# GpSimd forms every fourth channel's scan input from deltas spread by DMA

## The edit

For e = 3, 7, ..., 59 (the last channel of every row but the last) GpSimd instead of VectorE makes `dbx`. Its delta comes from SBUF: ScalarE copies the rows of delta of the last group (32 partitions x 1024) out of PSUM, one DMA stores them in DRAM, and for each row two DMAs read one 4 KB row back, each to 64 partitions (256 KB), into one of three `delta_wide` tiles. GpSimd does `added(j)` ahead of the product of channel 4j. TensorE still spreads the deltas of these channels for ScalarE's exp, which now waits for that spread. TensorE's sum over a row's products moves: the first half after the spread of the next row's last channel, the second half after the spread of the channel behind that. The store stands ahead of the twelve `stack` DMAs in SyncE's order, the reads behind them.

```diff
+        WIDE = 3
+        delta_dram = nc.dram_tensor("delta_scratch", (HALVES, PER, SEQ), f32, kind="Internal").ap()
...
+        delta_rows = region("ssm", SEQ)
+        delta_wide = [region("ssm", SEQ) for _ in range(WIDE)]
...
             return ps[:, i * BANK:(i + n) * BANK]
 
         SLOTS = 3
+
+        def on_pool(e):
+
+            return e % GROUPS == GROUPS - 1 and e < DI - 1
+
+        def on_dve_upto(e):
+            return sum(not on_pool(i) for i in range(e + 1))
 
         def slot(e):
 
...
+        rows_ready, rows_stored, pool_dbx_ready = sem("rows_ready"), sem("rows_stored"), sem("pool_dbx_ready")
+        wide_in = [sem(f"wide_in{b}") for b in range(WIDE)]
...
 
 
 
+            sp.wait_ge(rows_ready, 1)
+            last = GROUPS - 1
+            sp.dma_start(delta_dram.rearrange("b j n -> (b j) n"), delta_rows[32 * last:32 * last + 32, :])\
+              .then_inc(rows_stored, 16)
+
             for p, groups in ((0, (0, 1)), (1, (0, 1)), (2, (0, 1)), (0, (2,)), (1, (2,)), (2, (2,)),
                               (0, (3,)), (1, (3,)), (2, (3,))):
                 sp.wait_ge(part_ready[p], 2)
...
                     sp.dma_start(stack[32 * p:32 * p + 32, g * SEQ:(g + 1) * SEQ],
                                  pieces[p][32 * g:32 * g + 32, :]).then_inc(stack_in[g], 16)
 
+            sp.wait_ge(rows_stored, 16)
+            for j in range(PER - 1):
+                if j >= WIDE:
+
+                    sp.wait_ge(pool_dbx_ready, j - WIDE + 1)
+                for half in range(HALVES):
+                    sp.dma_start(delta_wide[j % WIDE][DI * half:DI * half + DI, :],
+                                 delta_dram[half, j:j + 1, :].broadcast_to([DI, SEQ])).then_inc(wide_in[j % WIDE], 16)
 
             regs = control_registers(sp, "sp")
             steps_done, _, _ = counters(sp, "sp")
...
                 pool_e.wait_ge(scanned, e + 1)
                 return prod[GROUPS * (j % 2) + g], state[e % GROUPS]
 
+            def added(j):
+                e = GROUPS * j + GROUPS - 1
+                pool_e.wait_ge(wide_in[j % WIDE], 16 * HALVES * (j // WIDE + 1))
+                if j:
+
+                    pool_e.wait_ge(scanned, e - GROUPS + 1)
+                pool_e.tensor_tensor(dbx[e % GROUPS], bx, delta_wide[j % WIDE], ALU.mult).then_inc(pool_dbx_ready, 1)
+
+            pool_e.wait_ge(bx_ready, 1)
             for e in range(DI - 2):
+                j, g = divmod(e, GROUPS)
+                if g == 0 and j < PER - 1:
+                    added(j)
                 to, of = product(e)
                 pool_e.tensor_tensor(to, of, cn, ALU.mult).then_inc(prod_ready, 1)
             to, of = product(DI - 2)
...
                 act.wait_ge(part_rest, c + 1)
                 act.activation(pieces[1][:, column_half(c)], rest[:, column_half(c)], ACT.Copy)\
                    .then_inc(part_ready[1], 1)
+            act.wait_ge(delta_done, 2)
+            rows = slice(32 * (GROUPS - 1), 32 * GROUPS)
+            act.activation(delta_rows[rows, :], bank(2, 2)[rows, :], ACT.Copy).then_inc(rows_ready, 1)
             act.wait_ge(c_done, 2)
             act.activation(cn, bank(4, 2), ACT.Copy).then_inc(c_ready, 1)
 
...
             for e in range(DI):
                 j, g = divmod(e, GROUPS)
                 decay = slot(e).rearrange("p (q n) -> p q n", q=PAIRS)
-
-                act.wait_ge(dbx_ready, e + 1)
+                if on_pool(e):
+                    act.wait_ge(delta_spread, e + 1)
+                else:
+
+                    act.wait_ge(dbx_ready, on_dve_upto(e))
                 act.activation(decay[:, :, 1:HW], decay[:, :, 1:HW], ACT.Exp,
                                scale=wt["a"][:, PER * g + j:PER * g + j + 1]).then_inc(da_ready, 1)
                 act.activation(decay[:, :, 0], zero_bf[:, 0:PAIRS], ACT.Copy).then_inc(da_ready, 1)
...
                 dve.tensor_tensor(dbx[e % GROUPS], bx, slot(e), ALU.mult).then_inc(dbx_ready, 1)
 
             def scan(e):
-                dve.wait_ge(dbx_ready, e + 1)
+                if on_pool(e):
+                    dve.wait_ge(pool_dbx_ready, e // GROUPS + 1)
+                else:
+                    dve.wait_ge(dbx_ready, on_dve_upto(e))
                 dve.wait_ge(da_ready, 2 * e + 2)
                 if e >= GROUPS:
 
...
 
             added(0)
             for e in range(DI - 1):
-                added(e + 1)
+                if not on_pool(e + 1):
+                    added(e + 1)
                 scan(e)
 
-            dve.wait_ge(dbx_ready, DI)
+            dve.wait_ge(dbx_ready, on_dve_upto(DI - 1))
             dve.wait_ge(da_ready, 2 * DI)
             dve.wait_ge(prod_ready, DI - GROUPS)
             for c in range(2):
...
                 if e == 1:
 
                     pe.wait_ge(part_rest, 2)
+                    pe.wait_ge(rows_ready, 1)
                 if e == 2:
                     pe.wait_ge(c_ready, 1)
                 if e >= SLOTS:
...
                     for c in range(2):
                         pe.matmul(bank(c), zero_bf[:, 0:128], zero_bf[:, :], start=True, stop=False)
                     pe.wait_ge(chosen_ready, 2)
-                if j and g >= 2:
+
+
+                if j and g == 3:
                     pe.wait_ge(prod_ready, GROUPS * j)
-                    ins = add_products(j - 1, g - 2)
-                    if g == 3:
-                        ins.then_inc(prod_summed, 1)
+                    add_products(j - 1, 0)
+                if j > 1 and g == 0:
+                    add_products(j - 2, 1).then_inc(prod_summed, 1)
+            add_products(PER - 2, 1).then_inc(prod_summed, 1)
 
 
             pe.wait_ge(scanned, DI - 2)
```

## What the kernel has to compute

```python
delta, Bv, Cv = xs @ W_delta, xs @ W_B, xs @ W_C          # 64 channels, 64 states
deltaA = exp(einsum('bld,dn->bldn', delta, A))
deltaB = einsum('bld,bln->bldn', delta, Bv)
def step(state, inp):
    dA_i, dB_i, x_i, C_i = inp
    state = dA_i * state + dB_i * x_i[:, None, :]
    return state, einsum('bdn,bn->bd', state, C_i)
```

## The kernel as it stood

| | |
|---|---|
| median of 3 runs | 390.79 us |
| the profiled execution's own time | 389.85 us |
| its span | 388.0 us |
| mean granted TensorE clock | 0.786 |
| VectorE busy | 314.8 us (81% of the span) |
| GpSimd busy | 206.1 us (53%) |
| ScalarE busy | 150.3 us (39%) |
| TensorE busy with matmuls | 259.8 us (67%) |
| VectorE in the stretch 150 to 200 us | busy 50.00 of 50 us |
| GpSimd in the same stretch | busy 35.58 of 50 us |

### One profiled run, no edit

One profiled execution on the slowest core, in us unless ns is written; L12 is line 12 of the kernel. 1 busy time (PEld: TensorE's weight loads), 2 busy tenths in 40 slices (PEclk: granted clock), 3 DMA queues, 4 the chain that ended last, 5 costly groups with the idle time before them and its releaser, 6 DMA issues. The chain is left out here.

```text
span 388.0 us, 4170 instructions
## 1 busy us (share of the span) xinstructions
PE 259.8 (67%) x1396; PEld 100.2 (26%) x1396; DVE 314.8 (81%) x247; ACT 150.3 (39%) x244; POOL 206.1 (53%) x101
## 2 busy tenths in 40 slices
PE   5978998997946356446544563565366478788973
PEld 1437766763410000000000000000000033235621
DVE  1089999945599999999999999999999994334732
ACT  1065776661643333333333333333333350215430
POOL 1244999950047777777777777777777760000000
PEclk9898999999985665665656656665665599999999
DMA  6000000000210000000000000000000000000000
GB/s 211 33 0 2 2 0 0 0 1 0 55 27 2 0 0 1 0 0 2 0 0 1 0 0 0 2 0 0 1 0 0 0 3 0 12 15 0 0 0 27
DMA packets 2494, 3.82 MB, mean 10 GB/s; under 512 B 687, under 2 KB 1712, under 8 KB 2480
## 3 DMA queue, kind: packets, MB, share of 16 engines
q1 hardware_dynamic: 2348, 3.58, 3.2%
q10 hardware_dynamic: 132, 0.07, 0.1%
HBM read 2.59 MB, written 0.26 MB: 7 GB/s over the span
## 5 line engine op out<-in xcount | busy, mean ns | idle before, releaser
L343 POOL TENSOR_TENSOR pool<-pool 128x1024 f32<-128x1024 f32 x62 | 145.8, 2351 | 85.2 <-DVE pool L608 84.3
L608 DVE TENSOR_TENSOR_SCAN pool<-ps,pool 128x1024 f32<-128x1024 f32 x63 | 144.0, 2285 | 0.2 <-ACT ps L434 0.2
L432 ACT ACTIVATE ps<-ps,ssmw 128x1020 f32<-128x1020 f32 x64 | 69.5, 1085 | 134.6 <-DVE pool L600 134.6
L919 PE MATMUL ps<-pool,picks 96*128 96x512 bf16 x120 | 54.7, 553 | 70.3 <-DVE pool L608 70.2
L600 DVE TENSOR_TENSOR pool<-pool,ps 128x1024 f32<-128x1024 f32 x64 | 76.6, 1199 | 1.2 <-PE ps L900 1.2
L925 PE MATMUL ps<-pool,chosen 128*32 128x512 f32 x256 | 57.6, 991 | 24.1 <-POOL pool L343 21.7
L919 PEld LDWEIGHTS ps<-pool,picks 96*128 96x128 bf16 x120 | 7.6, 106 | 137.6 <-DVE pool L608 112.6
L397 ACT ACTIVATE pool<-ps 128x1024 f32<-128x1024 f32 x36 | 34.7, 1025 | 20.5 <-PE ps L822 20.5
L822 PE MATMUL ps<-cst,pool 128*128 128x128 f32 x288 | 36.5, 283 | 3.7 <-DVE pool L215 3.7
L822 PEld LDWEIGHTS ps<-cst,pool 128*128 128x128 f32 x288 | 32.9, 145 | 10.3 <-issue 10.3
L786 PE MATMUL ps<-zero_bf 128*128 128x512 bf16 x121 | 31.2, 404 | 2.6 <-POOL zero_bf L299 1.4
(11 more groups left out here) (127 smaller groups left out, 191.3 us busy)
## 6 DMA issues: line engine op xcount, KB each, us to landing
ssmw<-ssm_w_dram SPq DMA_DIRECT2D x1, 896.0 KB, 8.8
pool<-pool SPq DMA_DIRECT2D x12, 64.0 KB, 2.0
offw<-offset_w_dram SPq DMA_DIRECT2D x1, 576.0 KB, 6.6
cst<-const_dram SPq DMA_DIRECT2D x1, 426.0 KB, 7.2
xq<-x_dram SPq DMA_DIRECT2D x2, 128.0 KB
out_dram<-fin SPq DMA_DIRECT2D x2, 128.0 KB
convw<-conv_w_dram SPq DMA_DIRECT2D x1, 144.0 KB, 7.2
pool<-w_up_dram SPq DMA_DIRECT2D x2, 64.5 KB
```

What stands on the lines that cost most here:

```text
L343: pool_e.tensor_tensor(to, of, cn, ALU.mult).then_inc(prod_ready, 1)
L432: act.activation(decay[:, :, 1:HW], decay[:, :, 1:HW], ACT.Exp, scale=wt["a"][:, PER * g + j:PER * g + j + 1]).then_inc(da_ready, 1)
L608: dve.tensor_tensor_scan(state[e % GROUPS], slot(e), dbx[e % GROUPS], 0.0, ALU.mult, ALU.add)\
L919: ins = pe.matmul(slot(e)[:, column_half(c)], picks[:, j * 128:(j + 1) * 128], stack[0:96, g * SEQ + c * BANK:g * SEQ + (c + 1) * BANK], s ...
```

## Measured

Faster: a run takes 3.3% less time than it did.

The kernel with the change takes 378.92 us (median of 10 runs, 377.59 to 384.12) against 391.01 us before (median of 10, 389.86 to 395.78); the ratio is 0.9665, with a 95% interval of 0.9623 to 0.9706. "Scan stage" always means the time from the start of the first scan to the start of the first half of the last one.

What follows compares the result with a forecast made beforehand. The prediction took VectorE to bound the scans before and after the change. It summed 390.8 - 16.7 + 2 (start) + 2 (end) = 378.1, rounded up to 378.5 us for small GpSimd gaps, between 375.5 and 384.0.

Steps and rivals of the forecast that it cites:

- The gain: In the scans, added leaves VectorE for 15 of 64 channels: 15 x 1.11 = 16.7 us, all on the path.
- A row of four channels: In the scans, VectorE's time for a row falls by one added: 13.24 - 1.11 = 12.1 us.
- The loss at the start: Stack DMAs wait for delta's copy, the first wide tile lands about 5 us later, and scan(3) waits some 2 us.
- The loss at the end: After the last scan, the gate input and GpSimd's last product come about 2 us later against that scan.
- GpSimd works off that lag only slowly: Through the scans, GpSimd at 11.8 us a row against VectorE's 12.1 stays late, carrying about 2 us to the end.
- The strongest way to the other side: GpSimd slowed by VectorE beside it: a row takes 14.75 us, 1.5 over before, giving 413 us; chance of slower 0.07.

Runs made afterwards that it cites:

- rows 1 to 7: The change, but GpSimd makes the last channel's scan input only in rows 1 to 7 (7 channels instead of 15): 383.01 us, ratio 0.9812 to the kernel before.
- rows 1, 3, ..., 13: The change, but GpSimd makes the last channel's scan input only in these alternating rows (7 channels instead of 15): 388.92 us, ratio 0.9897 to the kernel before.
- rows 8 to 14: The change, but GpSimd makes the last channel's scan input only in rows 8 to 14 (7 channels instead of 15): 387.02 us, ratio 0.9843 to the kernel before.

## Review

### Why the prediction was right

The main cause is VectorE's time: before, VectorE was busy without a pause through the scans, and the change takes 15 of its 64 multiplications (added) away. Each was worth 1.131 us wherever it stood: with 7 moved channels the scan stage was 7.92 us shorter in three different arrangements, and with 14 it was 15.84 us shorter. With the copy, the store, the reads, GpSimd's extra multiplications and the moved sums in place for 14 rows, but VectorE's 64 multiplications kept, it took the 207.58 us of before, to the hundredth.

- The gain was forecast as 15 x 1.11 = 16.7 us. It measures 15 x 1.131 = 17.0. A row of four channels was forecast at 12.1 us and took 12.12.
- The loss at the start was forecast as 2 us and is 3.39 + 1.08 = 4.5 us. This term was mis-sized twice. The first read of 512 KB was given 5 us and had landed 6.5 us after its issue (111.94 to 118.48). And a second wait was not seen: GpSimd is late in row 1, TensorE's sums wait for its products, and a spread in TensorE's order behind them comes 1.08 us late for VectorE. With row 0 left on VectorE both waits were gone and the scan stage was 3.54 us shorter, which is 3.39 + 1.08 less the 1.13 of the channel given back, to 0.2 us. By an estimate these 0.2 us are VectorE's own overlap: a scan is 2.28 us long and the next begins 2.18 after it, and each of the two waits takes one such overlap of 0.1 away. With the sums at their old places the second wait was 3.51 us instead of 1.08; their move is worth 2.1 us here, and nothing in the rows after.
- The loss at the end was forecast as 2 us and is none: from the last scan to the layer's output it took 12.58 us before and after. The step that failed was "GpSimd works off that lag only slowly". Five operations back to back take GpSimd 11.5 us (118.48 to 129.99), not the 5 x 2.35 = 11.8 that the sum of durations gives, so it gains 0.6 us a row on VectorE's 12.12 and catches up in the seventh row: its first pause stands at 197.18 us. Even the forecast's own 12.1 and 11.8 give back about 5 us over 14 rows, more than the 2 us that it carried to the end. TensorE's matmul for the gate input does begin later against the last scan (1.94 us ahead of it, before 3.17), but not for GpSimd's lag: with VectorE's multiplications kept and the sums moved it was 1.96, with the sums at their old places and GpSimd late at the start it was 3.18. And it had room: the gate was ready 2.2 us before its use (316.60 against 318.82), and is now ready 0.6 us before (307.03 against 307.66).
- Together 17.0 - 4.5 = 12.5 us against 12.30 measured in the scan stage, and 391.0 - 12.3 = 378.7 against 378.92. That the forecast of 378.5 came so near was luck in these two terms: the start was 2.5 us too cheap and the end 2 us too dear. The gain, which is the larger part, was right for the reason given.
- The strongest way to the other side was GpSimd slowed by VectorE beside it to 2.95 us for 1024 columns. It did not occur: its operations take 2,357 ns in the mean against 2,351 before. The Trainium skill, "SBUF — State Buffer", section "Who interferes with whom", says that a VectorE instruction with two inputs in SBUF contends with a GpSimd instruction that reads SBUF. Both of VectorE's operations in the scans take one input from PSUM; by that rule they leave GpSimd alone, and the trace agrees (2,357 against 2,351 ns). The 2.95 us were never one operation's: they are the two half products at the very end, of 1,268 and 1,722 ns. Much of the length is thus that of two instructions in place of one (2 x 1.27 = 2.5 us, an estimate); the second half product is 0.45 us longer than the first and runs beside a multiplication of VectorE with both inputs in SBUF (316.23 to 317.04 us), which fits that rule, but no run here took the two apart.

### What to carry to other kernels

An engine that is busy without a pause through a stage pays back every operation taken off it, one for one, as long as the engine that takes it over has room in each period: here 1.13 us a channel, with GpSimd at 11.5 of 12.1 us a row. The price lies at the start, where the new helper's first input comes through a queue that has other work: leave the first unit of work on the old engine and move from the second on (375.3 us here against 378.9). When a stage's gain does not appear in the whole time, compare the stage in the two traces before doubting the cause: here a stretch at TensorE's lower clock in a later step took back 5.8 of 7.9 us.

### What the runs showed of the hardware

TensorE's granted clock in the attention step goes either way, and that is where the 5 us lie. In all eight traces the step, from the write of `fin` to the attention's output, is of one of two lengths:

| kernel | that execution's time | attention step | granted clock in it |
|---|---|---|---|
| before | 389.85 us | 29.4 us | 1.00 |
| the change | 380.08 us | 29.5 us | 1.00 |
| sums at their old places | 381.75 us | 29.8 us | 1.00 |
| rows 1 to 7 | 382.49 us | 29.8 us | 1.00 |
| VectorE keeps its work | 396.25 us | 34.8 us | 0.85 |
| rows 1, 3, ..., 13 | 389.06 us | 35.2 us | 0.85 |
| row 0 on VectorE | 381.14 us | 34.6 us | 0.85 |
| rows 8 to 14 | 387.39 us | 34.7 us | 0.85 |

The two kernels with seven adjoining rows begin it at 335.52 and 335.54 us and part in it. Windows of the kernel with rows 1 to 7 and then of that with rows 8 to 14; the columns are span, busy time of PE, PEld, DVE, ACT and POOL, granted clock, DMA share and GB/s:

```profile
322.00:338.00 16.00, 12.16 (x60) 4.45 (x58) 5.92 (x20) 3.27 (x5) 0.00 (x0) 1.00 0.04 8
338.00:345.00 7.00, 6.10 (x29) 3.46 (x28) 1.56 (x5) 2.16 (x4) 0.00 (x0) 1.00 0.07 19
345.00:355.00 10.00, 8.89 (x50) 6.43 (x49) 6.40 (x8) 4.78 (x21) 0.00 (x0) 1.00 0.00 0
355.00:372.00 17.00, 14.08 (x88) 6.25 (x88) 8.37 (x15) 6.18 (x17) 0.00 (x0) 1.00 0.00 0
```

```profile
322.00:338.00 16.00, 12.10 (x59) 4.43 (x58) 5.86 (x20) 3.26 (x5) 0.00 (x0) 1.00 0.05 8
338.00:345.00 7.00, 6.10 (x29) 3.46 (x28) 1.56 (x5) 2.17 (x4) 0.00 (x0) 1.00 0.07 19
345.00:355.00 10.00, 8.89 (x44) 6.07 (x42) 5.34 (x7) 4.16 (x18) 0.00 (x0) 0.84 0.00 0
355.00:372.00 17.00, 15.46 (x78) 8.01 (x78) 6.95 (x9) 5.54 (x19) 0.00 (x0) 0.79 0.00 0
```

Up to 345 us TensorE does the same work at the same clock in both; then one kernel keeps 2.4 GHz, and the other has part of the attention step at 1.2 GHz. VectorE writes the step's output at 365.31 us in the one and at 370.24 in the other, 4.9 us later. From 322 to 345 us TensorE's busy time was alike in both to 0.1 us, so no cause is shown, and why all four executions with rows 1, 3, ..., 13 took 388.49 to 389.06 us, none the 383 of the others with seven channels, stays open. In the profiled execution after, a shorter stretch of this kind (granted clock 0.79 from 317.50 to 333.40 us, against 1.00 from 328.69 to 343.60 before) is most of its 1.1 us between the first argmax and the last write of `fin`.

GpSimd's operations overlap a little when none waits: they start 2.30 us apart (11.51 us for five) while each is shown as 2.35 us long. The Trainium skill, "Perfetto Trace Analysis", section "GPSIMD Engine Instruction", advises for this engine to "time them by the start-to-start spacing of consecutive instructions"; with that spacing GpSimd gains 0.6 us a row on VectorE, with the durations 0.4.

The reads of one 4 KB row to 64 partitions landed 3.4 to 6.4 us after their issue, 4.0 in the median, and moved 205 to 262 GB/s while three tiles were filled in a row, far more than the 43 GB/s that the rows ask for. The page counts 10.46 MB read from HBM against 2.59 before: the 7.87 MB more are 30 x 256 KB, so a read that spreads one 4 KB row to 64 partitions fetches the row 64 times.
